# Six blocks of a graph layer summed by gathers instead of five, in two groups of three lanes

**Profile.** The page is one execution under the profiler, slowest core; times in us unless marked ns, Lnnn a source line. Parts: engine busy times, 40 slices in busy tenths (PEclk is TensorE's granted clock), DMA queues, the critical chain, the costliest instruction groups (busy, mean ns, idle before and its releaser), DMA issues.

```text
span 1625.5 us, 43903 instructions
## 1 busy us (share of the span) xinstructions
PE 1491.6 (92%) x13882; PEld 1332.8 (82%) x13883; DVE 1026.1 (63%) x2913; ACT 671.9 (41%) x1710; POOL 911.3 (56%) x674
## 2 busy tenths in 40 slices
PE   5998245999999999999999999999959999999996
PEld 3786145888888888888889888888849999999995
DVE  6575777666777666666666666777744544555453
ACT  3545673433333333333344443333304444444442
POOL 3112574588888888888888887111113344444443
PEclk9898666999999999999999999999979999999998
DMA  8102225555444443221111111111153444434441
GB/s 263 46 35 69 91 85 147 129 87 88 85 87 85 79 78 69 55 42 34 35 30 33 33 33 33 44 44 47 56 177 64 72 71 71 71 66 67 73 67 26
DMA packets 133772, 116.49 MB, mean 72 GB/s; under 512 B 37763, under 2 KB 127010, under 8 KB 133558
## 3 DMA queue, kind: packets, MB, share of 16 engines
q0 software_dynamic: 69200, 53.48, 20.6%
q1 hardware_dynamic: 63926, 61.62, 12.6%
q10 hardware_dynamic: 576, 0.53, 0.1%
HBM read 89.27 MB, written 48.82 MB: 85 GB/s over the span
## 4 chain that ended last, share of the span: by engine, by line
PE 79%; DMA 2%; DVE 2%; issue 1%; ACTq 0%; POOL 0%; POOLq 0%; SPq 0%; ACT 0%; DVEq 0%
PE psum_all L1632 43%; PE psum_all L1880 11%; PE psum_all L1889 10%; PE psum_all L1577 8%; PE psum_all L1588 3%; DMA out<-kv_region 2%; PE psum_all L1869 1%; PE psum_all L1602 1%; DVE kv_region L1445 1%; PE psum_all L1595 1%; PE psum_all L1589 1%; DMA x_rows<-kv_region 0%; POOL out L1746 0%; DMA kv_region<-x_rows 0%; DVE io L1460 0%
## 5 line engine op out<-in xcount | busy, mean ns | idle before, releaser
L1632 PE MATMUL psum_all<-r_region,kv_region 128*128 128x256 bf16 x6468 | 820.3, 272 | 3.0 <-DVE io L1462 3.0
L1632 PEld LDWEIGHTS psum_all<-r_region,kv_region 128*128 128x128 bf16 x6468 | 595.1, 98 | 67.1 <-DVE io L1462 3.5
L1374 POOL DMA_INDIRECT kv_region<-hs_rows,glist x320 | 529.8, 1656 | 98.1 <-issue 87.8
L1406 ACT CAST kv_region<-psum_all 128x490 bf16<-128x490 f32 (+1 forms) x572 | 321.0, 564 | 548.2 <-PE psum_all L1577 542.7
L1746 POOL DMA_INDIRECT out<-kv_region x105 | 165.5, 1576 | 244.5 <-DMA out<-kv_region 178.2
L1445 DVE TENSOR_TENSOR kv_region<-iota_lo,lists 128x1024 bf16<-128x1024 bf16 x348 | 239.4, 688 | 22.4 <-PE psum_all L1577 16.2
L1577 PE MATMUL psum_all<-kv_region 128*128 128x98 bf16 x2816 | 223.7, 209 | 8.2 <-PEq L1164 7.3
L1386 POOL DMA_INDIRECT x_rows<-wk,slot_i x98 | 118.3, 1207 | 196.9 <-DVE slot_i L1521 152.6
L1577 PEld LDWEIGHTS psum_all<-kv_region 128*128 128x128 bf16 x2816 | 189.9, 98 | 21.7 <-issue 7.4
L1880 PE MATMUL psum_all<-kv_region 128*128 128x128 f32 x1680 | 206.2, 276 | 0.0
L1889 PE MATMUL psum_all<-r_region,kv_region 128*128 x840 | 198.5, 379 | 0.0
(11 more groups left out here) (256 smaller groups left out, 1383.1 us busy)
## 6 DMA issues: line engine op xcount, KB each, us to landing
kv_region<-x_rows SPq DMA_DIRECT2D x105, 129.0 KB, 2.1
hs_rows<-g_region SPq DMA_DIRECT2D x49, 128.0 KB, 1.7
io<-xnt SPq DMA_DIRECT2D x49, 128.0 KB, 2.5
r_region<-in_x SPq DMA_DIRECT2D x12, 512.0 KB, 4.8
io<-in_x SPq DMA_DIRECT2D x48, 128.0 KB, 2.1
out<-io SPq DMA_DIRECT2D x48, 128.0 KB, 1.7
kv_region<-hs_rows,glist POOLq DMA_INDIRECT x320
xnt<-io POOLq DMA_DIRECT2D x38, 128.0 KB, 2.0
```

What stands on the lines that cost most here:

```text
L1374: pool.indirect_dma_start(out=acc[:, j, :], in_=hs_rows[:, :], out_offset=None, in_offset=bass.IndirectOffsetOnAxis(ap=glist[:, j, slot:sl ...
L1406: act.copy(adj[:, r, :, k * BANK_COLS:k * BANK_COLS + n], ring[:, 0:BLOCKS * BANK_COLS].rearrange("p (i q) -> p i q", q=BANK_COLS)[:, :, 0 ...
L1632: last = pe.matmul(ps_am[r][:, 0:D], adj[:, rd, i, :], parts[:, i, j, :], start=(i == 0 and j == 0), stop=(i == BLOCKS - 1 and j == PARTS ...
```

**Starting point.**

| what | before |
|---|---|
| time, median of 3 (lowest to highest) | 1626.23 us (1624.22 to 1627.67) |
| the profiled execution: its own time, its span | 1627.27 us, 1625.5 us |
| TensorE matmuls busy, share of the span | 1491.6 us, 92% |
| VectorE busy | 1026.1 us, 63% |
| ScalarE busy | 671.9 us, 41% |
| GpSimd busy | 911.3 us, 56% |
| TensorE's share of the chain that ended last | 79% |
| gathers (L1374) | 320, 529.8 us busy |

**Reference program.**

```python
src = jnp.concatenate([edge_index[0], loop])
dst = jnp.concatenate([edge_index[1], loop])
...
h = x @ W
out = jax.ops.segment_sum(h[src] * norm[:, None], dst, num_segments=N) + b
return jnp.where(out > 0, out, prelu_a * out)
```

**Modification.**

`GATHERED` goes from 5 to 6, so that 43 blocks are dense. The gathers go in the order of `LANE_ORDER`: three blocks are summed first, by turns, and then the other three. A step holds ten gathers instead of nine. The first three gathered blocks are finished behind dense blocks 22, 25 and 28, the others behind 39, 40 and 41. The two scatters of a block, which stood at the end of a step, stand behind the fourth gather of the next step. With `WIDTH = 1`, `glist` holds the same indices in the same shape otherwise. The loops are unrolled from step 22 on instead of 36. One semaphore is merged into another.

```diff
-GATHERED = 5
+GATHERED = 6
 DENSE = BLOCKS - GATHERED
-GATHER_AFTER = (36, 38, 40, 41, 42)
-PER_STEP = 9
+GATHER_AFTER = (22, 25, 28, 39, 40, 41)
+PER_STEP = 10
+WIDTH = 1
+LANES = GATHERED // WIDTH
+LANE_ORDER = [0, 1, 2] * SLOTS + [3, 4, 5] * SLOTS
...
             def add_rows(n):
-                k, j = n // GATHERED, n % GATHERED
+                lane, k = LANE_ORDER[n], LANE_ORDER[:n].count(LANE_ORDER[n])
                 slot = MAX_DEG if k == 0 else k - 1
                 if k > 0:
-                    pool.wait_ge(s_acc[j], 16 * k)
+                    pool.wait_ge(s_acc[lane], 16 * k)
                     passed(pool)
...
-            added = 0
+            TOTAL = len(LANE_ORDER)
+            LAG = 4
+            added, ready = 0, []
             for s in range(BLOCKS + 1):
                 if multiplies(s):
-                    for n in range(added, min(added + PER_STEP, GATHERED * SLOTS)):
-                        add_rows(n)
-                    added += PER_STEP
-                for e, re in finished_in(s, s % 2):
-                    scatter(e, re)
-            assert added >= GATHERED * SLOTS
+                    for n in range(PER_STEP):
+                        if n == LAG:
+                            for e, re in ready:
+                                scatter(e, re)
+                            ready = []
+                        if added < TOTAL:
+                            add_rows(added)
+                            added += 1
+                ready += finished_in(s, s % 2)
+                if LAG >= PER_STEP or s == BLOCKS:
+                    for e, re in ready:
+                        scatter(e, re)
+                    ready = []
+            assert added == TOTAL
```

More of the change, by code:

```diff
@@ L111, in gps_layer @@
         lists = sb("lists", [P, 2, DENSE, NODE_PAIRS], BF16)
-        glist = sb("glist", [P, GATHERED, SLOTS], I32)
+        glist = sb("glist", [P, LANES, SLOTS, WIDTH], I32)
         io = sb("io", [P, 8 * D])
@@ L290, in gps_layer @@
         s_counted = sem("s_counted")
-        s_bccopied = sem("s_bccopied")
         s_deg = sem("s_deg")
@@ L523, in _ @@
                 pe.wait_ge(s_zeros, 1)
-                pe.wait_ge(s_bccopied, 1)
+                pe.wait_ge(s_bc, 2)
                 def zeros(start):
@@ L587, in _ @@
                 act.copy(b1_t[:], psum[6][:, D:D + EXPERTS * FC])
-                act.copy(gate_bc[:], psum[6][:, 3 * P:3 * P + EXPERTS]).then_inc(s_bccopied, 1)
+                act.copy(gate_bc[:], psum[6][:, 3 * P:3 * P + EXPERTS]).then_inc(s_bc, 1)
                 act.wait_ge(s_ln, 6)
@@ L905, in gather_rows @@
                     dve.wait_ge(s_z, Z_OPS * 7 + 1)
-                    dve.scalar_tensor_tensor(out=glist[:], in0=beyond, scalar=NOWHERE, in1=ell[:, DENSE:BLOCKS, :],
-                                             op0=ALU.mult, op1=ALU.add)
+                    for w in range(WIDTH):
+                        dve.scalar_tensor_tensor(out=glist[:, :, :, w], in0=beyond[:, w::WIDTH, :], scalar=NOWHERE,
+                                                 in1=ell[:, DENSE + w:BLOCKS:WIDTH, :], op0=ALU.mult, op1=ALU.add)
                 def keep_lists(c):
@@ L1273, in gps_layer @@
         s_put = [sem(f"s_put{r}") for r in range(2)]
-        s_acc = [sem(f"s_acc{j}") for j in range(GATHERED)]
+        s_acc = [sem(f"s_acc{j}") for j in range(LANES)]
         ps_ring = [psum[0], psum[1], psum[2], psum[7]]
@@ L1290, in gps_layer @@
         assert len(SEQ) == BLOCKS and SEQ[-1] < DENSE
+        assert all(LANE_ORDER.count(lane) == SLOTS for lane in range(LANES))
         FIRST_STATIC = GATHER_AFTER[0] // 2 * 2
@@ L1368, in add_rows @@
             def add_rows(n):
-                k, j = n // GATHERED, n % GATHERED
+                lane, k = LANE_ORDER[n], LANE_ORDER[:n].count(LANE_ORDER[n])
                 slot = MAX_DEG if k == 0 else k - 1
                 if k > 0:
-                    pool.wait_ge(s_acc[j], 16 * k)
+                    pool.wait_ge(s_acc[lane], 16 * k)
                     passed(pool)
                 pool.indirect_dma_start(
-                    out=acc[:, j, :], in_=hs_rows[:, :], out_offset=None,
-                    in_offset=bass.IndirectOffsetOnAxis(ap=glist[:, j, slot:slot + 1], axis=0),
+                    out=acc[:, lane, :], in_=hs_rows[:, :], out_offset=None,
+                    in_offset=bass.IndirectOffsetOnAxis(ap=glist[:, lane, slot, :], axis=0),
                     bounds_check=PADDED - 1, oob_is_err=False,
-                    compute_op=ALU.bypass if k == 0 else ALU.add).then_inc(s_acc[j], 16)
+                    compute_op=ALU.bypass if k == 0 else ALU.add).then_inc(s_acc[lane], 16)
             def scatter(e, re):
@@ L1457, in residual @@
                     sums = acc[:, SEQ[b] - DENSE, :]
-                    dve.wait_ge(s_acc[SEQ[b] - DENSE], 16 * SLOTS)
+                    dve.wait_ge(s_acc[(SEQ[b] - DENSE) // WIDTH], 16 * SLOTS)
                     passed(dve)
```

**Estimate beforehand.** The prediction took TensorE's 20.82 us step as the pace, with GpSimd falling behind it at ten gathers a step: 1626 - 19 (one dense step less) + 40 (lag paid) = 1647 us, range 1622 to 1668 us.

**Effect.** New time over old: 1.0215, so slower.

The kernel after takes 1661.68 us (median of four runs, 1660.63 to 1663.38), the kernel before 1626.37 us (four runs, 1624.22 to 1627.67). The ratio is 1.0215, with a 95% interval of 1.0199 to 1.023: 35.3 us slower.

What follows compares the result with a forecast made beforehand.

Steps and rivals of the forecast that it cites:

- One dense step less saves 19 us: TensorE's block steps: one more gathered block removes a 20.82 us step; 1.03 us of L1588 and some 0.8 us of matmuls stay.
- GpSimd needs 22.5 us a step and falls behind by 1.7 us: GpSimd in dense steps: ten gathers and a scatter pair take 22.5 us, 1.7 us a step behind TensorE.
- 25 us of lag are free, used up by step 14: Scatters awaited by the norm L1484: 28.6 us less pair and landing, plus TensorE's tolerance, leave 25 us of free lag.
- The 1.5 us by which TensorE can bear a late norm: TensorE behind the norm L1484: some 1.5 us of its lateness costs nothing, counted into the 25 us of free lag.
- No lag at the start, as a gather lands within 4 us of its issue and three lanes then cost nothing: Kernel start: 24 gathers at 1.85 us end at 309 us, about when the first places are ready; landings expected within 4 us.
- 65 us of lag in all, of which 25 us stay free: GpSimd's total lag: 61 us over 36 dense steps plus 4 us for early gathered blocks' scatters; 25 us free.
- The 40 us that this left to be paid: Lag beyond the free 25 us: late scatters hold VectorE, then TensorE, and put 40 us back onto the path.
- Each late scatter costs its lateness as it comes, and the early gathered blocks only 4 us of GpSimd's time: Block steps: beyond 25 us each late scatter holds VectorE and TensorE; three early gathered blocks' scatters add 4 us of lag.
- The strongest way to the other side: GpSimd's gathers at 1.85 us: a step costs 21.6 us, 7 to 10 us are paid, about 1616 us; faster given 0.16.

**Why the prediction was right, and where its terms were off.**

The prediction was 1647 us, slower, with 1622 to 1668 us; 1661.7 us lies inside, 15 us above the likeliest case. The main cause of the outcome is the tenth gather of each step: GpSimd, which issues the indirect DMAs, then needs 22.6 us for a step in which TensorE needs 20.82 us. With that one number put into the kernel before, it took 1659.2 us instead of 1626.2 us; with nine instead of ten in the kernel after (and 58 instead of 64 rounds a block) it took 1612.2 us instead of 1661.7 us.

- *One dense step less saves 19 us.* 17.2 us, by the block steps of the kernel before against those of the run with nine gathers, which waits for no scatter. A gathered block costs TensorE about 3 us and not 1.8: the two gaps around one are 22.59 and 1.17 us and the next 20.93 us, where two dense steps are 41.64 us.
- *GpSimd needs 22.5 us a step and falls behind by 1.7 us.* 22.6 us and 1.8 us. A gather cost 1.97 us before, 1.98 us after, whatever the lanes. Its instruction is the issue alone: in the kernel after a gather instruction of 1.98 us was over at 273.3 us, and GpSimd then still stood idle for 3.33 us ahead of the next, until an earlier gather had landed. The Trainium skill says so of DMAs from this engine (Perfetto Trace Analysis, section "DMA Instruction — SWDGE (GPSIMD)"): the profiled interval ends when the descriptors are made, not when the data has moved. By it, the trace agrees.
- *25 us of lag are free, used up by step 14.* In the kernel before with ten gathers the scatters began 25.9 us after their block's places were ready when the first norm waited for them, sixteen steps in rather than fourteen. The 1.5 us by which TensorE can bear a late norm came out too: one that was 2.08 us late made its step 0.55 us longer. The double buffer of `x_row` is what sets this: a norm waits for the scatters of the block two before it.
- *No lag at the start, as a gather lands within 4 us of its issue and three lanes then cost nothing.* This is the step that failed, and the larger part of the 15 us. I let the first 24 gathers run at 1.85 us each, 44.4 us in all. In the kernel after, with three lanes, they took 55.1 us. Five of them waited 9.3 us in all above the usual gap, as the gather before in their lane landed late: one issued at 268.00 us held back the next of its lane until 276.68 us, 8.7 us. The median over the run, 3.8 us from issue to landing, is what I had expected, but it does not hold at the start. So the first scatter came 11.0 us after its block's places were ready. With six lanes for these 24 gathers alone the waits were gone, the gathers took 44.4 us and the kernel 1649.7 us, 12 us less. Why the early gathers landed late stays open.
- *65 us of lag in all, of which 25 us stay free.* The 40 us that this left to be paid would, but for the start, have come out nearly right, and that was luck, as two errors cancelled. 51.5 us were paid and 18.7 us were left when the gathers ended, so by my estimate GpSimd fell behind by some 70 us: 11 us at the start and 59 us in the steps, 6 us less than forecast. Against that, 18.7 us stayed free and not 25 us.
- *Each late scatter costs its lateness as it comes, and the early gathered blocks only 4 us of GpSimd's time.* The course was another. Of the 51.5 us, some 19 went in ordinary steps before the first gathered block and the other 32 or so around the three early ones, 20 of them in one step, as a step that finishes two blocks needs the scatters of the block before it a step sooner. Behind the third nothing was paid any more, though gathers were issued for another 174 us. Moving the three blocks nine steps later gave 1669.4 us, 7.7 us more, as 10.2 us of lag were left unpaid instead of 18.7 us.
- The sum with measured terms, by the two profiled spans: 1625.5 + 1.8 (later start) - 17.2 + 51.5 + 0.2 = 1661.8 us. Against the forecast, 11.5 us of the 15 us lie in the paid lag, 1.8 us in the dense step and 1.8 us in the later start. The later start is not put down to the change: in these six traces the first gather began anywhere from 263.3 to 266.7 us, and at 265.0 us in a kernel that differs from the one after only in the places of three blocks.

The strongest way to the other side was a gather at 1.85 us. It didn't come: a gather without disturbance takes 1.55 + 0.30 us in the kernel after too, but in each step some take 1.8 us or more: in the step that starts at 544 us the ten took 1.55 to 1.91 us. What stretches them wasn't tested.

**What to carry to other kernels.**

An engine that is busy 56% of the whole span can be full in the stretch that counts: add up its work in one step, gaps between instructions included, and hold that against the step of the engine that sets the pace. Work moved to it is free up to that sum and costs its full rate beyond it; a buffer behind it puts the loss off, here by twelve to eighteen steps. Where an engine never idles, a few microseconds lost at its start are lost at the end: 11 us of early lag cost 12 us with ten gathers a step, and 5.3 us of it cost nothing with nine. Chains in which each DMA waits for the one before need more lanes where landing takes longer, here 9 to 10 us instead of 4 us; the median over the whole run hides that.

**What the runs showed of the hardware.**

The long wait cost TensorE more than its idle time. The stretches of the kernel after around it, TensorE alone (us, busy, granted clock, DMA share, GB/s):

```profile
778.80:782.20 3.40, 3.26 (x19) 0.50 0.57 120
788.20:792.40 4.20, 0.00 (x0) 1.00 0.43 61
794.00:801.90 7.90, 0.00 (x0) 0.50 0.41 73
801.90:806.20 4.30, 4.29 (x27) 0.51 0.63 120
806.20:811.00 4.80, 4.80 (x53) 1.00 0.47 64
```

TensorE stood idle for 13.8 us, from 788.1 us on. The granted clock was still full up to 792.4 us, had fallen to half (1.2 GHz) by 794 us, and stayed there for the first 4.3 us of work, in which nine matmuls of L1646 took 2.13 us, against 1.14 us at the full 2.4 GHz. The Trainium skill tells the same (TensorE: Matmul & The Clock Gate, "Part 1: The HAM clock gate"): an idle array falls to half rate, and activity releases it; by that rule, the trace agrees.

Around that wait, the starts of L1602 lie 42.65 us apart (769.02 to 811.67 us), where the same stretch took 22.65 us in the run with nine gathers. Of these 20 us, two waits on TensorE make 13.8 + 2.3 us, the second being this one:

```profile
778.94 0.69 PE L1609 MATMUL psum_all<-ident,wk 128*128 128x128 f32 x2 [2.33 <-DVE wk L1500]
```

Behind it, too, the clock was at half for 3.4 us. By my estimate the two stretches at half clock cost (4.3 + 3.4)/2 = 3.9 us, which is the rest of the 20 us. The short waits of ordinary steps left little: the one shown in the section on the result stood idle for 1.58 us and its step ran over by 1.81 us, and from 300 to 778 us the granted clock of the kernel after was 1.00.
